# Layer 1's probabilities times V in three split passes, and the start of the kernel rewritten

**Trace summary.** How to read it: one execution, slowest core, us unless ns; L and a number is a source line. 1 busy time by engine, 2 the same in 40 slices (tenths; PEclk the granted TensorE clock), 3 DMA queues, 4 the chain that set the end, 5 groups by cost and what they waited for, 6 DMA issues and landing times.

```text
span 1418.0 us, 32371 instructions
## 1 busy us (share of the span) xinstructions
PE 1379.5 (97%) x9061; PEld 1239.7 (87%) x9061; DVE 1129.5 (80%) x3109; ACT 911.5 (64%) x2629; POOL 409.6 (29%) x507
## 2 busy tenths in 40 slices
PE   5999999999999999999999999999999999999997
PEld 4888888888888888888889999999999998998886
DVE  6877766766767767778798888888888888888678
ACT  4656655656656656777666666666666665666974
POOL 3434333333333323555631111111111111111455
PEclk9999999999999999999999999999999999999999
DMA  4121111121121121222244444444444444442012
GB/s 148 62 72 60 70 64 52 62 71 52 59 74 52 59 74 59 82 74 81 97 134 129 129 129 132 131 131 131 133 134 133 133 132 122 125 118 69 11 35 67
DMA packets 77557, 130.54 MB, mean 92 GB/s; under 512 B 10928, under 2 KB 17360, under 8 KB 77520
## 3 DMA queue, kind: packets, MB, share of 16 engines
q1 hardware_dynamic: 77376, 130.00, 30.1%
q10 hardware_dynamic: 144, 0.07, 0.0%
HBM read 26.22 MB, written 4.19 MB: 21 GB/s over the span
## 4 chain that ended last, share of the span: by engine, by line
PE 87%; ACT 4%; DVE 3%; issue 3%; DMA 1%; POOL 1%; SPq 0%; ACTq 0%; DVEq 0%; POOLq 0%
PE ps_proj L1757 23%; PE ps_proj L1724 13%; PE ps_y L1846 12%; PE ps_o L1833 7%; PE ps_s L1806 7%; PE ps_tr L1820 7%; PE ps_s L1802 6%; PE ps_o L1835 6%; PE ps_tr L1774 4%; PE ps_proj L1888 1%; DMA y<-in_weights 1%; PE ps_s L1860 1%; ACT xT_full L678 1%; ACT scratch L690 0%; ACT probs L643 0%
## 5 line engine op out<-in xcount | busy, mean ns | idle before, releaser
L1082 DVE TENSOR_SCALAR probs<-probs,inv_sum 128x256 f32<-128x256 f32 (+1 forms) x512 | 170.4, 375 | 9.1
L643 ACT ACTIVATE probs<-probs,neg_max 128x128 f32<-128x128 f32 (+1 forms) x256 | 114.0, 452 | 93.8 <-DVE neg_max L1071 93.7
L1846 PE MATMUL ps_y<-w_high,oT_high 128*128 128x256 f32 (+1 forms) x512 | 155.1, 303 | 2.3 <-DVE oT_low L1094 1.7
L1724 PE MATMUL ps_proj<-xq_high,w_high 128*128 128x256 f32 x512 | 156.9, 307 | 0.0
L398 POOL CAST w_high<-w_stage (+1 forms) x64 | 39.2, 613 | 404.9 <-DMA w_stage<-in_weights 404.9
L1833 PE MATMUL ps_o<-probsT,v 128*128 128x256 f32 x512 | 154.0, 382 | 1.7 <-ACT probsT L617 1.0
L1724 PE MATMUL ps_proj<-xq_low,w_high 128*128 128x256 f32 x512 | 144.8, 283 | 0.0
L1724 PE MATMUL ps_proj<-xq_high,w_low 128*128 128x256 f32 x512 | 144.5, 282 | 0.0
L1846 PE MATMUL ps_y<-w_low,oT_high 128*128 128x256 f32 (+1 forms) x512 | 143.7, 281 | 0.0
L1846 PE MATMUL ps_y<-w_high,oT_low 128*128 128x256 f32 (+1 forms) x512 | 143.6, 281 | 0.0
L428 POOL TENSOR_TENSOR meansq<-sumsq,eps_sum 128x4 f32<-128x4 f32 x128 | 28.3, 221 | 377.4 <-DVE sumsq L1024 358.5
(11 more groups left out here) (221 smaller groups left out, 4275.6 us busy)
## 6 DMA issues: line engine op xcount, KB each, us to landing
w_stage<-in_weights SPq DMA_DIRECT2D x64, 256.0 KB, 2.7
scratch<-rot_a SPq DMA_DIRECT2D x128, 128.0 KB, 2.3
base_sum<-rot_b SPq DMA_DIRECT2D x128, 128.0 KB, 2.3
xq_high<-xT_high SPq DMA_DIRECT2D x63, 256.0 KB, 2.3
xq_low<-xT_low SPq DMA_DIRECT2D x63, 256.0 KB, 2.4
xv_high<-xT_high SPq DMA_DIRECT2D x63, 256.0 KB, 2.3
xv_low<-xT_low SPq DMA_DIRECT2D x63, 256.0 KB, 2.4
res<-in_x SPq DMA_DIRECT2D x14, 256.0 KB, 2.8
```

Of the source, the lines that this page charges most:

```text
L643: last = act.activation(probs[:, h, t, 0:n], src, ACT.Exp, scale=1.0 if layer == 0 else -1.0, bias=neg_max[:, h, t:t + 1], accum_out=row_s ...
L1082: last = dve.tensor_scalar(probs[:, h, t, 0:n], probs[:, h, t, 0:n], inv_sum[:, h, t:t + 1], None, ALU.mult)
L1724: last = pe.matmul(ps_proj[i % 2][:, hh * T:(hh + 1) * T], w_part[w][:, lo:lo + D], xq_part[a][:, c], start=(hh == 0 and n == 0), stop=(n ...
L1846: last = pe.matmul(ps_y[:, t * E:(t + 1) * E], oT_part[a][:, h, t * P:(t + 1) * P], w_cols(base, 6 + h // 2, (h % 2) * E, E, w), start=(h ...
```

**Old kernel.**

| | value |
|---|---|
| time, median of 3 runs | 1418.59 us (1418.44 to 1419.59) |
| profiled execution | 1419.76 us, span 1418.0 us |
| TensorE matmul (PE) busy | 1379.5 us, 97% |
| VectorE (DVE) busy | 1129.5 us, 80% |
| ScalarE (ACT) busy | 911.5 us, 64% |
| GpSimd (POOL) busy | 409.6 us, 29% |
| share of PE in the chain that ended last | 87% |

**Task.**

```python
def _L0_attn_ref(x, wq, wk, wv, wo, q_scale, k_scale):
    q = jnp.einsum('bse,ehd->bshd', x, wq)
    k = jnp.einsum('bse,ehd->bshd', x, wk)
    v = jnp.einsum('bse,ehd->bshd', x, wv)
    qn = rms_norm(q, q_scale)
    kn = rms_norm(k, k_scale)
    scores = jnp.einsum('bqhd,bkhd->bhqk', qn, kn)
    attn = jax.nn.softmax(scores, axis=-1)
    out = jnp.einsum('bhqk,bkhd->bqhd', attn, v)
    return jnp.einsum('bqhd,hde->bqe', out, wo)
...
x = L0_attn_x
x = x + _layernorm(_L0_attn_ref(_layernorm(x), ...))
x = x + _layernorm(_L0_ffn_ref(_layernorm(x), ...))
```

**Modification.** Layer 1's units 0 to 24 hold V and the transposed probabilities as a high part (written by ScalarE) and a low part (subtracted by VectorE), and multiply them in three passes; the other seven units of layer 1 and all of layer 2 keep the float32 PV. In the same units ScalarE squares each head by itself with a sum along the row, where it squared four heads at once and VectorE summed them. The first eight units copy into y where they added to a cleared y. The first weights are loaded in pairs with a semaphore for each, and TensorE runs 10 and 9 matmuls on the identity matrix before and after its first transposes. The orders of the five engines are rewritten in the start, in layer 1, in the last unit of layer 2 and in the experts' stage, where two exponentials of the gate move from ScalarE to GpSimd as powers of e. The diff, cut to its core:

```diff
+        v_part = [nc.alloc_sbuf_tensor_at("v_high", [P, NT, GW], F32R, offset=v_at), v_low]
+        probsT_part = [nc.alloc_sbuf_tensor_at("probsT_high", [P, 2, NT, T], F32R, offset=probsT_at),
+                       nc.alloc_sbuf_tensor_at("probsT_low", [P, 2, NT, T], F32R, offset=base_sum_at)]
...
-            def load_first_weights(lo, hi):
-                sp.dma_start(first_w[:, lo * GW:hi * GW].rearrange("p (s c) -> p s c", c=GW),
-                             weights[lo:hi].rearrange("s p c -> p s c")).then_inc(first_w_in, 16)
+            def load_first_weights(k):
+                sp.dma_start(first_w[:, 2 * k * GW:2 * (k + 1) * GW].rearrange("p (s c) -> p s c", c=GW),
+                             weights[2 * k:2 * k + 2].rearrange("s p c -> p s c")).then_inc(first_w_in[k], 16)
...
+            def load_first_x(b):
+                sp.dma_start(first_x[b][:] if b == 0 else first_x[b], x_d[b]).then_inc(res_in, 16)
...
+            def unit_0_start(U):
+
+                load_first_x(0)
+                load_first_weights(0)
+                wait_for(res_in, 16)
+                load_first_x(1)
+                wait_for(first_w_in[0], 16)
+                load_first_weights(1)
+                load_first_weights(2)
+                load_first_weights(3)
+                wait_for(res_in, 32)
+                load_first_x(2)
+                load_constants()
+                load_weight(STEPS)
+                wait_for(xT_ready, 2)
+                load_xq(1)
...
             def unit_1_prologue(U, n, b, ln):
 
                 V = U + 1
-                rms_power(V, 0)
                 split_high(U)
                 ln_power(ln)
+                rms_power(V, 0)
                 rms_power(V, 1)
                 rms_power(V, 2)
+                rms_power(V, 3)
                 xT_low(n, b)
-                rms_power(V, 3)
                 split_low(U)
...
+            def unit_0_start(U):
+
+                ln_power(0, 0)
+                ln_power(1, 1)
+                ln_power(2, 0)
+                rms_power(0, 0)
+                split_weight(STEPS, 0)
+                rms_power(0, 1)
+                rms_power(0, 2)
+                rms_power(0, 3)
+                split_weight(STEPS, 1)
...
+            def gate_power(k):
+
+                pool.wait_ge(gate_step, GATE_STEPS + GATE_EXP_STEPS[k])
+                src, dst = (gate[n][:, GATE_TILES[1]].rearrange("p t x -> p (t x)") for n in (0, k + 1))
+                pool.tensor_tensor(dst, e_base[:], src, ALU.pow).then_inc(gate_exp, 1)
...
+            def unit_3_first(U):
+
+                sum_bias_terms(U, 0)
+                gate_power(0)
+                sum_bias_terms(U, 1)
+                gate_power(1)
+                add_bias_to(U, 0)
...
+            def high_probsT(U, h):
+                act.wait_ge(tr_done, transposes_before(U, 0) + 5 + h)
+                if h < 2:
+                    act.wait_ge(pv_done, 4 * U)
+                else:
+                    act.wait_ge(pv_done, 4 * U + h - 1)
+                act.activation(probsT_part[0][:, h % 2].rearrange("p k q -> p (k q)"), ps_tr[h % 2][:], ACT.Copy).then_inc(probsT_high_done, 1)
+
+            def high_v(U, t, V):
+                act.wait_ge(proj_done, 6 * V + 5 + t)
+                if t == 0:
+                    act.wait_ge(pv_done, 4 * U + 4)
+                act.activation(v_part[0][:, t], ps_proj[t][:], ACT.Copy).then_inc(v_high_done, 1)
...
             def square_sums(V, i):
 
                 act.wait_ge(proj_done, 6 * V + i + 1)
                 act.wait_ge(sumsq_done, 4 * V + (i - 1 if i >= 2 else 0))
+                src = ps_first[i] if isinstance(V, int) and V == 0 else ps_proj[i % 2]
                 for h in range(GH):
-                    last = act.activation(scratch[:, i % 2, h * D:(h + 1) * D], ps_proj[i % 2][:, h * D:(h + 1) * D], ACT.Square,
+                    last = act.activation(scratch[:, i % 2, h * D:(h + 1) * D], src[:, h * D:(h + 1) * D], ACT.Square,
                                           accum_out=sumsq[:, i, h:h + 1])
                 last.then_inc(sumsq_done, 1)
-
-            def square(V, i):
-                act.wait_ge(proj_done, 6 * V + i + 1)
-                if i >= 2:
-                    act.wait_ge(sumsq_done, 4 * V + i - 1)
-                else:
-                    act.wait_ge(sumsq_done, 4 * V)
-                src = ps_first[i] if isinstance(V, int) and V == 0 else ps_proj[i % 2]
-                act.activation(scratch[:, i % 2], src[:], ACT.Square).then_inc(sq_done, 1)
...
+            def first_w_high(k):
+                cols = slice(2 * k * GW, 2 * (k + 1) * GW)
+                act.wait_ge(first_w_in[k], 16)
+                act.activation(w_part[0][:, cols], first_w[:, cols], ACT.Copy).then_inc(w_high_done, 2)
...
+            def unit_0_start(U):
+
+                first_w_high(0)
+                xT_out(0, 0, None, ps_first_x[0])
+                first_w_high(1)
+                first_w_high(2)
+                first_w_high(3)
+                square_sums(0, 0)
+                xT_out(1, 1, None, ps_first_x[1])
+                first_root()
+                square_sums(0, 1)
+                square_sums(0, 2)
+                square_sums(0, 3)
+                first_v(0)
+                first_v(1)
+                xT_out(2, 2, None, ps_first_x[2])
+                copy_tables()
...
-            def sum_squares(V, i):
-                dve.wait_ge(sq_done, 4 * V + i + 1)
-                dve.tensor_reduce(sumsq[:, i], scratch[:, i % 2].rearrange("p (h d) -> p h d", h=GH),
-                                  axis=X, op=ALU.add).then_inc(sumsq_done, 1)
+            def low_probsT(U, h):
+                dve.wait_ge(probsT_high_done, 4 * U + h + 1)
+                high, low = (x[:, h % 2].rearrange("p k q -> p (k q)") for x in probsT_part)
+                dve.tensor_tensor(low, ps_tr[h % 2][:], high.bitcast(F32), ALU.subtract).then_inc(probsT_copied, 1)
+
+            def low_v(V, t):
+                dve.wait_ge(v_high_done, 2 * V + t + 1)
+                src = ps_first[4 + t] if isinstance(V, int) and V == 0 else ps_proj[t]
+                dve.tensor_tensor(v_part[1][:, t], src[:], v_part[0][:, t].bitcast(F32), ALU.subtract).then_inc(v_copied, 1)
...
-            def add_y(U):
+            def add_y(U, first=False):
                 dve.wait_ge(y_done, U + 1)
                 y_b = y[:, bass.ds(seq(U), 1)].rearrange("p b t e -> p (b t e)")
-                dve.tensor_tensor(y_b, ps_y[:], y_b, ALU.add).then_inc(y_added, 1)
-
-
-            def prologue_stats(b, x=res):
+                if first:
+                    dve.tensor_copy(y_b, ps_y[:]).then_inc(y_added, 1)
...
+            def unit_1(U, first=False):
 
                 V = U + 1
                 low_qkT(U, 0)
                 low_qkT(U, 1)
-                sum_squares(V, 0)
+                row_max(U, 0, 0)
                 low_qkT(U, 2)
-                row_max(U, 0, 0)
-                low_qkT(U, 3)
-                scale_qk(V, 0)
-                row_max(U, 1, 0)
-                normalise(U, 0, 0)
-                sum_squares(V, 1)
-                normalise(U, 1, 0)
-                row_max(U, 2, 0)
-                scale_qk(V, 1)
-                sum_squares(V, 2)
-                row_max(U, 3, 0)
-                normalise(U, 2, 0)
-                scale_qk(V, 2)
-                normalise(U, 3, 0)
-                o_low(U, 0, 0)
-                sum_squares(V, 3)
-                scale_qk(V, 3)
-                o_low(U, 1, 0)
-                add_y(U)
...
+            def unit_1_prologue(U, b):
+
+                V = U + 1
+                prologue_stats(b)
+                low_qkT(U, 0)
+                low_qkT(U, 1)
+                prologue_mean(b)
+                low_qkT(U, 2)
+                row_max(U, 0, 0)
                 prologue_out(b)
+                low_qkT(U, 3)
+                scale_qk(V, 0)
+                row_max(U, 1, 0)
+                normalise(U, 0, 0)
+                row_max(U, 2, 0)
+                normalise(U, 1, 0)
+                scale_qk(V, 1)
                 row_max(U, 3, 0)
+                low_probsT(U, 0)
                 normalise(U, 2, 0)
-                scale_qk(V, 1)
-                sum_squares(V, 2)
-                o_low(U, 0, 0)
+                low_probsT(U, 1)
                 normalise(U, 3, 0)
                 scale_qk(V, 2)
-                sum_squares(V, 3)
+                low_probsT(U, 2)
+                o_low(U, 0, 0)
+                low_probsT(U, 3)
+                scale_qk(V, 3)
                 o_low(U, 1, 0)
-                scale_qk(V, 3)
-                add_y(U)
+                low_v(V, 0)
+                low_v(V, 1)
+                add_y(U, True)
...
-            def clear_y(quarter):
-
-                n = NB // 4
-                dve.memset(y[:, quarter * n:(quarter + 1) * n], 0.0)
+            def first_done():
+                dve.wait_ge(const_in, 16 * N_CONST)
```

(198 more changed lines are left out.)

307 lines of the change are left out of this document (124 added, 183 removed).

**Effect.** Faster: a run takes 1.4% less time than it did.

The changed kernel takes 1401.14 us (median of four, 1399.31 to 1402.32), beside 1419.09 us for the kernel before. The ratio is 0.9862, with a 95% interval from 0.985 to 0.9873: about 19.6 us by the ratio, 18 us by the medians. The prediction was 1395 us, with a range of 1387 to 1404.

The account below looks back on a forecast made before the run. TensorE was taken to bound the middle of layer 1, and ScalarE to be full in the experts' stage. Savings of 15 + 4 + 2 + 2.5, about 23.5 us, gave 1395 us, with a range of 1387 to 1404 us.

Parts of the forecast that it names:

- PV in three passes: Layer 1, 25 changed units: six split passes take 0.71 us against 0.86 a head, saving 0.6 us a unit, 15 us.
- what is taken off TensorE comes off the time: Middle of layer 1: TensorE is busy for all of 100 us, so its savings count if other engines keep up.
- The start: Before TensorE's steady work at 28.91 us: ScalarE sums shorten the chain, paired weights let splitting start earlier; 4 us.
- The clears of y: Behind unit 0: clears of 0.91 us each delay the next unit's VectorE work; without them some 2 us return.
- The experts' stage: ScalarE is full there, 19.61 of 20 us; two exponentials fewer, with their function changes, return 2 to 3 us.
- The danger named against the forecast: 25 units: longer ScalarE-VectorE handover holds PSUM banks, TensorE waits 1 us or more each; about 1422 us; slower given 0.04.

**Why the prediction was right in direction and range, and too large by 6 us.**

It forecast 1395 us and 1401.14 was measured, from 1419.09: faster, inside the range, with about three quarters of the expected gain.

**PV in three passes, forecast as 15 us: this is the term that was mis-sized.** The pace of the passes was read rightly. Six of them took 0.72 us where one head's float32 matmuls take 0.86. The step that failed is "what is taken off TensorE comes off the time", with the room of the other engines judged by their busy share. With the plain PV put back into the changed kernel, and all else kept, a steady unit took 21.21 us against 21.00 with the split one: 0.21 us a unit, not 0.6, and 5.65 us over units 1 to 24. Of the 0.56 us that the passes save by themselves (four times 0.86 less four times 0.72), 0.23 go to the last head's PV, which waits for VectorE to subtract the low part of its probabilities. With that subtraction cut to a quarter of its columns (the others then keep older values) the unit took 20.77 us and the kernel 1396.44. Another 0.12 us stands at the projection of the next unit's v, 1.51 us where 1.39 is its pace. By the trace it waits for its PSUM bank: in each of twelve units read, four in each of three kernels with the split PV, its first weight load starts 0.13 to 0.14 us behind the end of VectorE's scaling that reads this bank, and 0.27 to 0.28 us behind it with the plain PV, where the projection takes 1.40 us. No run took this wait away. The 0.56 us less these two are the 0.21 that were measured. In the steady part VectorE had 22 us idle of every 100, and the wait was there all the same: what counts is when the copy and the subtraction end, not how busy their engines are.

The wait for the subtraction could not be ordered away either. With the last head's PV moved behind one more output projection, it waited no longer, and the unit grew to 21.15 us, since the next output projection then waited for that head's result to come by way of ScalarE and VectorE.

**The orders of layer 1, not counted at all.** The same run with the plain PV shows that the new orders and the squares on ScalarE gave 0.19 us in a steady unit, 21.40 to 21.21. In units 2 to 4, which also normalise the next sequence, they cost: 21.93 us before, 22.40 with the new orders and plain PV, 22.04 with the split one. The split gave 0.36 us there and the orders took 0.47, so that no gain was left. Moving VectorE's statistics and output out of the way of the low parts left these units at 22.10 to 22.15 us, as the wait passed on to the scaling of q and k.

**The start, forecast as 4 us: right in size, and partly for a reason that was not named.** The first y was written at 46.22 us in place of 50.98, 4.8 us earlier, and TensorE began the transposes of the first unit at 24.19 us where it had been 28.91. About 1.4 us of it are TensorE's clock (estimate): in the kernel before the granted clock was 0.59 and 0.56 in the two stretches from 28 to 32 us, where its first transposes and first projection took 1.97 and 1.86 us, against 1.02 and 1.40 in the changed kernel at 1.00. Whether the matmuls on the identity matrix kept the clock up, and how the rest is shared by the weight pairs and the squares on ScalarE, was not tried. With the plain PV put back the first y came at 47.51 us, 1.3 us later, so a part is also the split PV in unit 0.

**The clears of y, forecast as 2 us: right in kind, too small.** In the kernel before, the two units that follow clears (1 and 5) are 1.4 us longer each than their neighbours, 2.8 in all. With the clears and the sums back in the changed kernel it took 1404.81 us, 3.4 us more by the ratios; units 1 and 5 were 3.8 us longer, of which about 1.5 are a granted clock that fell to 0.50 in unit 1.

**The experts' stage, forecast as 2 to 3 us for two exponentials and their table loads: more gain, and only half the reason.** The stage went from 105.60 to 99.88 us. With the exponentials back on ScalarE the kernel took 1399.71 us, no slower, and the stage 100.56 us. The kernel before had eight function table loads of 1.28 us from 1306 us on, the changed one has one from 1294 us on, and this run three. The prediction was right that ScalarE and its table loads held the stage up: the chain of the kernel before stays almost wholly on ScalarE from 1312 to 1338 us with five of the loads in it, and TensorE waited 4.3 us for ScalarE in all, where the changed kernel shows no wait of TensorE for it:

```profile
PE ps_proj L1888 <- ACT scratch L690: 4.3, 3, 2.9
```

It was wrong that the two exponentials had to leave ScalarE for that. The gain is in the rest of what the change does there, the orders of the engines and ScalarE's loop written out, and which of these it is was not tried. And 1.9 of the 5.7 us are TensorE's clock: behind these waits the kernel before had it granted at 0.50 between 1340 and 1342 us, and 18 matmuls took 5.98 us, where the changed kernel has 4.11. The Trainium skill, "ScalarE: Activation LUTs", What ACT_TABLE_LOAD costs, has 1283 ns for the load and a drain of about 1380 ns behind it. The trace agrees on the load, 1.28 us, but shows no drain:

```profile
1325.35 1.28 ACT L716 ACT_TABLE_LOAD   x1
1326.64 0.22 ACT L716 ACTIVATE gate<-gate 128x16 f32<-128x16 f32 x1
```

**The change of layer, not forecast: 4 us lost.** Units 25 to 33 took 199.91 us against 195.84, with the same orders on both sides. The changed kernel and the five variants of it that keep the split PV all lost there, 0.7 to 4.1 us, and the one with the plain PV did not (195.43). But each figure is one execution. In the changed kernel 1.6 of the 4.1 us are a granted clock of 0.50 between 734 and 736 us, around the end of unit 32: 26 matmuls took 5.02 us, and 3.43 in the variant with the exponentials on ScalarE, which has the same program up to there and passes these units in 197.90 us. So 2.0 of the 4.1 us belong to the execution, and whether the split PV causes the rest was not shown.

**What made the kernel faster.** The main cause is a shorter unit of layer 1, by the split PV and by the new orders. By the profiled executions, 17.7 us are 10.2 us in layer 1's units 1 to 24 (5.65 by the split PV, 4.5 by the orders and the clears), 5.7 in the experts' stage, 4.8 in the start and 1.1 in layer 2, less 4.1 at the change of layer. The clock, which the prediction had left out, has a part in three of these: 1.9 and 1.4 us gained in the experts' stage and in the start, 1.6 lost at the change of layer. The split PV is the largest single cause that was isolated: 5.65 us, and up to 1.3 more in unit 0, of the 15 that were forecast for it. The danger named against the forecast was that the longer handover would hold the PSUM banks until TensorE waited 1 us a unit. The handover did hold TensorE, by 0.35 us a unit, but only the 0.12 us at the projection of v look like a wait for a bank; the 0.23 us are a wait for data. The time given for that case, 1422 us, does not follow from the prediction's own terms either: 25 units at 1 us above 1395 are 1420.

On the pace itself, the Trainium skill, "FP8 and Floating Point Precision", TensorE Precision Notes, gives true float32 as four passes through the array. The trace agrees roughly: a float32 matmul of 256 columns stands as two instructions that take 0.43 us, and one split pass 0.12 us, so 3.6 passes. Going to three can then save at most a sixth of PV.

**What to carry to other kernels.**

When an operand is split on other engines, count the saved passes on TensorE and then the new chain, copy and subtraction, up to the matmul that reads it, head by head: here 0.56 us were saved in a unit and 0.21 arrived. A row of full busy time does not show waits of 0.1 to 0.25 us, since the modelled ends of matmuls cover them, so compare the pieces of the chain with their pace elsewhere (1.68 beside 1.45). And measure a change in many parts by the same event in every repetition, such as the write of one tile, since gains and losses of 4 us then show where they lie. Set the granted clock beside each stretch before a gain is put down to the change: here it moved single stretches by 0.5 to 2.8 us.

**What the runs showed that was not expected.**

TensorE's clock fell behind some of its waits and not behind others. In the experts' stage of the changed kernel and of its five variants that keep the powers on GpSimd, TensorE waits 2.9 us for a low part. Behind it the granted clock stayed at 1.00 in the changed kernel and in the one with the plain PV, and was 0.50, the 1.2 GHz level, for a stretch in the other four. These are the changed kernel and the one with the shorter subtraction (us, busy us by engine, then the granted clock, the third figure from the end):

```profile
1320.00:1322.00 2.00, 2.00 (x17) 1.91 (x16) 1.90 (x8) 2.00 (x6) 1.07 (x1) 1.00 0.00 0
...
1314.00:1316.00 2.00, 2.00 (x11) 2.00 (x11) 1.93 (x8) 2.00 (x6) 1.33 (x2) 0.50 0.00 0
```

The 24 matmuls behind the wait took 3.14 us in the first two kernels and 4.62 to 5.49 in the four. Less this excess, and 0.4 us at the next 12 matmuls in the two slowest, the stage takes 99.9 us in all six: nearly its whole spread of 2.8 us is the clock. What decides whether it falls is open.

The same view of the kernel before shows the two other places named above, in the start and behind the waits for ScalarE, and the third line is the change of layer in the changed kernel:

```profile
30.00:32.00 2.00, 2.00 (x9) 1.76 (x8) 1.18 (x3) 1.37 (x2) 0.04 (x1) 0.56 0.45 90
1340.00:1342.00 2.00, 2.00 (x6) 1.57 (x5) 2.00 (x4) 1.00 (x3) 0.94 (x1) 0.50 0.00 0
...
734.00:736.00 2.00, 2.00 (x12) 2.00 (x10) 0.71 (x2) 0.85 (x2) 1.28 (x1) 0.50 0.00 0
```

At the change of layer, in unit 31, two VectorE operations that should follow each other at 0.6 us stretch over 2.37 us in the changed kernel:

```profile
710.72 2.37 DVE L1169 TENSOR_TENSOR qk<-qk,base_sum 128x512 f32<-128x512 f32 x2
713.01 0.68 DVE L1214 TENSOR_TENSOR y<-ps_y,y 128x512 f32<-128x512 f32 x1
```

and over 1.28 us in the kernel with the clears back:

```profile
714.17 1.28 DVE L1169 TENSOR_TENSOR qk<-qk,base_sum 128x512 f32<-128x512 f32 x2
715.71 0.69 DVE L1214 TENSOR_TENSOR y<-ps_y,y 128x512 f32<-128x512 f32 x1 [0.26 <-PE ps_y L2013]
```

The 2.37 us came back to the hundredth in the two kernels in which VectorE's orders were untouched (the PV step and the exponentials). The other five kernels, which have other programs on VectorE, show 1.28 or 1.29 us. So the hole of 1.09 us seems to follow VectorE's program, and not the chance of a run; what makes it was not settled.

SyncE's issues of DMA, mostly 0.5 to 0.6 us, took 1.1 to 2.0 us two or three times between units 30 and 33 in every kernel with the split PV, for instance:

```profile
707.21 1.70 SPq L356 DMA_DIRECT2D res<-in_x  x1
```

The kernel before and the one with the plain PV show none there, though SyncE runs the same program with either PV. In the changed kernel a copy of rotated columns issued among these landed after 4.19 us and held up unit 32:

```profile
726.38 4.19 DMA base_sum<-rot_b
```

The same copy took 3.39 us with the exponentials on ScalarE and 2.37 in the kernel before. This is the part of the change of layer that stays open.
